# One sub's G formed three banks later, and all copies of G one place behind

## The chip, the cores and the metric

The kernel runs on the 8 cores of one Trainium2 chip, four on each of its two dies. Each core computes 64 of the 512 rows of the batch, with no exchange between cores. The metric is the device time of the slowest core, in microseconds (us).

## The reference

A recommendation tower. Every batch row looks up 64 embeddings of 16 numbers, one from each of 64 tables; that is x0 (64 fields by 16). Three layers of a compressed interaction network follow, each

```
h_next[b, n, d] = sum over i, j of  x0[b, i, d] * h[b, j, d] * W[i, j, n]
```

with 128 outputs n, starting from h = x0. The three results are summed over d, joined to 384 numbers z for each row, extended by 16 dense values, and sent through two layers with ReLU (400 to 512 to 256) and a last one to a single number. All is float32.

The third layer is only needed summed over d. So the kernel forms G[b, i, n] = sum over d of x0[b, i, d] * h2[b, n, d] first, and takes z3 from G and W2 in one product at the end.

## The kernel before, in words

**Tiling.** The 64 rows of a core times 16 values of d are 1024 columns, in two chunks (t = 0, 1) of 512. A chunk has four subs of 128 columns, that is 8 rows; subs are numbered 0 to 7 over both chunks. In a sub the second layer takes 16 places. A place is one PSUM bank of 512 numbers a partition, holding the products of the sub's h1 with W1 for four fields. Places are numbered 0 to 63 in a chunk, and 64 to 127 in the second one when counted through. There are four such banks (tps), used in turn: PE fills the bank of a place with three matmuls (fill_bank, L848), and before that waits until the place four earlier has been read.

**Who reads a bank.** Either ACT (scale_bank, L693), which multiplies four blocks by a column of x0 into y, whose sum POOL builds (add_pairs, L438); or DVE (take_bank, L574), which multiplies and adds into parts. A_SETS (line 62) says which: the places in it belong to ACT, the others to DVE. In subs 1 to 7 ACT has the odd places up to 13, and 14 or 15 in some; place 10 of a sub is DVE's, places 9 and 11 are ACT's. Sub 0 has a set of its own, with place 10 in it.

**Finishing a sub.** When the 16 places are read, the sums of POOL and DVE are joined to h2t (finish_sub): by POOL for subs 0 to 3, three places into the next sub (L461), and by DVE for the later ones, five places in (L563).

**G.** Then PE forms G of that sub (form_g, L876): it waits for h2t and for the masked x0 (xdiag), and issues five matmuls, one for z2 (in the PSUM bank side) and two for each half of G (one half in g_bank, one in side), just ahead of the fill of its place. ACT copies both halves rounded to fp32r into gsum (round_g, L709, written at L715). DVE subtracts the rounded values from G, for the rest that the rounding lost (g_rest, L557, written at L560), and has to wait for ACT's copy of the same half. The last sub's G is formed after all places, in the tail.

**What sets the order.** Every engine runs the places in one order (each_place), and the program of each engine holds constants that say ahead of which place its other work stands. An engine works strictly in that order; semaphores join the engines. The constant of interest is G_AT: counted from the start of the sub that follows, PE forms G at place G_AT = 9, ACT's round_g stands at G_AT + 2 = 11 and DVE's g_rest at G_AT + 3 = 12. Inside a place the order is, on PE: layer-0 products, G, fill; on ACT: other work (the rounding of h1 at place 29 of chunk 0 among it), round_g, the W2 rounding, the bank; on DVE: W2 and layer-0 work, finish_sub, g_rest, the bank.

**Beside it** in chunk 0 layer 0 is computed for later columns: DVE multiplies (L509, L505), ACT rounds every second product (L674), DVE subtracts (L537), PE adds into acc. Layer 0 of chunk 0's second half ends at place 27, its h1 is rounded by ACT at place 29 and split by DVE at place 30 (L543), and PE needs it from place 32. Layer 0 of chunk 1 runs over places 34 to 58. In the second chunk DVE and ACT split W2 into two parts in between (L719, L554).

**The tail.** After the last fill PE runs 18 matmuls that keep it busy (keep_warm), the first product of the top layers, G of sub 7, then z3 with 64 matmuls and the top layers.

Of the kernel before, what the change touches and what calls it, by code (L numbers as in the profile page):

```python
# [31 lines left out]
SUB = CH // P  # L32
# [22 lines left out]
KS = FIELDS // QUAD  # L55
PLACES = SUB * KS
SUBS = CHUNKS * SUB
# [50 lines left out]
FINISH_AT = 3  # L108
FINISH_V_AT = 5
FINISH_ON_V = SUB  # L110
G_AT = 9


def is_a(place):
    return place % KS in A_SETS[place // KS]
# [24 lines left out]
def sub_at(t, p, at):  # L140

    s = t * SUB + p // KS - 1
    return s if p % KS == at and s >= 0 else None


def build(nc, ins, out):
    with ExitStack() as ctx:
# [353 lines left out]
        def _(dve):  # L501
# [17 lines left out]
            def product(unit, g):  # L519
                slot, cols = ring_place(unit, g, PROD_RING), UNIT_COLS[unit]  # L520
                ring = ring_place(unit, g, ROLL)
                dve.wait_ge(roll_loaded[ring], 16 * (ring_turn(unit, g) + 1))
                if g == 0 and unit == 0:
                    dve.wait_ge(xx_copied, 1)
                elif g == 0:
                    dve.wait_ge(xx_loaded, 16 * 8)
                if unit == 0 and g < PROD_RING:
                    dve.wait_ge(first_prod_used, GROUPS)
                else:
                    dve.wait_ge(prod_used, GROUPS * unit + g - PROD_RING + 1)  # L530
                multiply(g, slot, cols, roll[:, ring, cols], xx[:] if unit else xx_half, prod_ready)

            def subtract(g):

                slot = ring_place(1, g, PROD_RING)
                dve.wait_ge(hi_ready, SPLIT.index(g) + 1)
                dve.tensor_tensor(lo[:, slot], prod[:, slot], hi[:].bitcast(F32), ALU.subtract).then_inc(lo_ready, 1)  # L537

            def split_h1(t, cols, hi_done, lo_done, z1_done, count):
                first = (t * CH + cols.start) // DIM  # L540
                samples = (cols.stop - cols.start) // DIM
                dve.wait_ge(hi_done, count)
                dve.tensor_tensor(h1_lo[:, t, cols], acc[:, cols], h1_hi[:, t, cols].bitcast(F32), ALU.subtract).then_inc(lo_done, 1)  # L543
                dve.tensor_reduce(z[:, 0, first:first + samples], acc[:, cols].rearrange("p (b d) -> p b d", d=DIM),
                                  AX_X, ALU.add).then_inc(z1_done, 1)

            def w1_rest(k):
                dve.wait_ge(w1_hi_ready, k + 1)
                dve.tensor_tensor(w1_lo[:, w1_parts[k]], w1[:, w1_parts[k]], w1_hi[:, w1_parts[k]].bitcast(F32),  # L549
                                  ALU.subtract).then_inc(w1_lo_ready, 1)  # L550

            def w2_rest(k):
                dve.wait_ge(w2_hi_ready, k + 1)
                dve.tensor_tensor(w2_part(k)[:, 1], w2_part(k, raw=True)[:, 1], w2_part(k)[:, 0].bitcast(F32),  # L554
                                  ALU.subtract).then_inc(w2_lo_ready, 1)

            def g_rest(s):  # L557
                for m in range(2):
                    dve.wait_ge(g_hi_ready, 2 * s + m + 1)
                    dve.tensor_tensor(g_half(s, m, 1), g_of(s, m).rearrange("p (b i) -> p b i", i=FIELDS),  # L560
                                      g_half(s, m, 0).bitcast(F32), ALU.subtract).then_inc(g_lo_ready, 1)

            def finish_sub(s):  # L563

                if s < FINISH_ON_V:
                    return
                dve.wait_ge(y_step, steps_before(s + 1))
                dve.wait_ge(d_done, QUAD * d_before((s + 1) * KS))
                dve.tensor_tensor(ysum[:, s % 2, 0:HALF], ysum[:, s % 2, 0:HALF],  # L569
                                  parts[:, s % 2].rearrange("p u n -> p (u n)"), ALU.add).then_inc(joined, 1)  # L570
                dve.wait_ge(joined, s - FINISH_ON_V + 1)
                dve.tensor_tensor(h2t[:, s, :], ysum[:, s % 2, 0:NF], ysum[:, s % 2, NF:2 * NF], ALU.add).then_inc(h2t_ready, 1)
# [44 lines left out]
            def place(t, p):  # L617
                if t == 0:
                    if p in W1_AT:
                        w1_rest(W1_EARLY + 1 + len(W1_BEHIND) + W1_AT.index(p))  # L620
                    if p in LATE_PROD_AT:
                        product(0, LATE_PROD_AT.index(p))
                    if p == LATE_H1_AT + 1:
                        split_h1(0, LATE, h1_hi_ready, h1_lo_ready, z1_summed, 1)
                    if p == W0_LO_AT:
                        dve.wait_ge(w0_hi_ready, 1)
                        dve.tensor_tensor(w0_lo[:], w0_split, w0_hi[:].bitcast(F32), ALU.subtract).then_inc(w0_lo_ready, 1)
                    if p in LO_AT:
                        subtract(SPLIT[LO_AT.index(p)])
                    if p in PROD_AT:  # L630
                        product(1, PROD_AT.index(p))
                    if p == H1_LO_AT:
                        split_h1(1, ALL, h1_hi_ready, h1_lo_ready, z1_summed, 2)
                if t == 1 and p in W2_LO_AT:
                    w2_rest(W2_LO_AT.index(p))
                s = sub_at(t, p, FINISH_V_AT)
                if s is not None:
                    finish_sub(s)
                s = sub_at(t, p, G_AT + 3)
                if s is not None:  # L640
                    g_rest(s)
                if not is_a(t * PLACES + p):
                    take_bank(t, p)

            each_place(place)
            finish_sub(SUBS - 1)

# [14 lines left out]
        def _(act):  # L662
            def copy_xx():

                act.wait_ge(xx_loaded, 16 * 4)
                act.activation(xx_half, xx[:, :, LATE], ACT.Copy).then_inc(xx_copied, 1)
# [81 lines left out]
            def place(t, p):  # L748
                if t == 0:
                    if p == LATE_XX_AT:  # L750
                        copy_xx()
                    if p == LATE_XCOL_AT + 2:
                        copy_xcol(0)
                    if p == LATE_H1_AT:
                        act.wait_ge(prod_used, GROUPS)
                        act.activation(h1_hi[:, 0, LATE], acc[:, LATE], ACT.Copy).then_inc(h1_hi_ready, 1)
                    if p == W0_HI_AT:
                        act.wait_ge(w0_summed, 1)
                        act.activation(w0_hi[:], w0_split, ACT.Copy).then_inc(w0_hi_ready, 1)
                    if p == XCOL_AT + 2:  # L760
                        copy_xcol(1)
                    if p in HI_AT:
                        round_hi(SPLIT[HI_AT.index(p)])
                    if p == H1_HI_AT:
                        act.wait_ge(prod_used, 2 * GROUPS)
                        act.activation(h1_hi[:, 1], acc[:], ACT.Copy).then_inc(h1_hi_ready, 1)
                if p in XDIAG_AT[t]:
                    diagonal(t, XDIAG_AT[t].index(p))
                s = sub_at(t, p, G_AT + 2)
                if s is not None:  # L770
                    round_g(s)
                if t == 1 and p in W2_HI_AT:
                    round_w2(W2_HI_AT.index(p))
                if is_a(t * PLACES + p):
                    scale_bank(t, p)
# [17 lines left out]
        def _(pe):  # L793
# [123 lines left out]
            def place(t, p):  # L917
                if t == 0:
                    if p == LATE_XCOL_AT:

                        pe.wait_ge(first_xcol, 1)
                        pe.wait_ge(xx_loaded, 16 * 4)
                        turn_x(0, range(HALF_SUB, SUB))
                    if p in LATE_L0_AT:
                        layer0(0, LATE_L0_AT.index(p))
                    if p == XCOL_AT:

                        pe.wait_ge(xcol_ready, 1)
                        pe.wait_ge(g_lo_ready, 2)
                        pe.wait_ge(xx_loaded, 16 * 8)  # L930
                        turn_x(1, range(SUB))
                    if p in L0_AT:
                        layer0(1, L0_AT.index(p))
                s = sub_at(t, p, G_AT)
                if s is not None:
                    form_g(s)
                fill_bank(t, p)

            each_place(place)

            def add_part(m, part):
# [110 lines left out]
```

## Time and profile before

| | |
|---|---|
| median of three timed runs | 204.6 us (204.18 to 205.57) |
| the profiled execution, its slowest core (core 1) | span 207.3 us |
| spans of the eight cores in it | 196.2 to 207.3 us |
| PE busy | 163.7 us (79%), 705 matmuls |
| DVE busy | 140.7 us (68%) |
| ACT busy | 109.6 us (53%) |
| POOL busy | 129.8 us (63%) |
| chain that ended last | PE 44%, DVE 21%, issue 13%, ACT 5% of the span |

The table is one execution on the slowest core; the timed runs are others. The profile gives no time for that execution other than its span. Busy shares are means over stages with different limits: the gathers and the first layer-0 pass fill the first 43 us, the places run from 43 to 172 us, the tail from there. Matmul durations overlap, since matmuls are pipelined: the step from one start to the next is what one costs.

In the rows below, a line of the timeline gives its start, its duration, the engine, the line in the code, the operation, what it writes and reads, how often (x), and in brackets how long the engine stood idle before it and for whom. A line merged from several instructions carries their joint duration.

### The profile page before, as it was taken

The numbers are of one execution on the slowest core, as the hardware profiler recorded it, in microseconds if no ns is written. First come the engines' busy times: TensorE is split into PE (matmuls) and PEld (weight loads), VectorE is DVE, ScalarE is ACT, GpSimd is POOL, SyncE is SP. The second block draws the span as 40 slices with busy tenths as digits, with TensorE's granted clock in tenths as the row PEclk, the third lists the DMA queues.
The fourth block names the chain that finished last, engine by engine and source line by source line (L and its number), as shares of the span: only waits on it lengthen the run. The fifth ranks groups of instructions, "written<-read, shape, count | busy, mean of one in ns | idle before, by whom it ended". The sixth has DMA issues, their size and how long they took to land.

```text
span 207.3 us, 2555 instructions; the slowest of 8 cores (196.2 to 207.3 us)
## 1 busy us (share of the span) xinstructions
PE 163.7 (79%) x705; PEld 121.3 (59%) x705; DVE 140.7 (68%) x346; ACT 109.6 (53%) x332; POOL 129.8 (63%) x112
## 2 busy tenths in 40 slices
PE   0093992269999999999999999988988989999200
PEld 0032781057888777567756777756855768798100
DVE  0009761236879779999996997899899989860100
ACT  0213562037847596656455798969868963602000
POOL 4778787605999899865984696885768756000000
PEclk9997599557999999999999999999999999799955
DMA  6994975660101948500003996000000420000000
GB/s 138 279 230 124 265 235 38 116 143 0 22 2 11 57 94 249 191 0 0 2 0 77 285 300 224 0 0 5 2 0 0 128 74 3 0 0 0 0 0 0
DMA packets 17758, 17.07 MB, mean 82 GB/s; under 512 B 9921, under 2 KB 12546, under 8 KB 17618
## 3 DMA queue, kind: packets, MB, share of 16 engines
q1 hardware_dynamic: 15778, 14.46, 27.9%
q10 hardware_dynamic: 944, 2.20, 4.1%
q0 software_dynamic: 1024, 0.26, 1.9%
q8 instruction: 5, 0.08, 0.1%
q14 instruction: 7, 0.06, 0.1%
HBM read 16.43 MB, written 0.49 MB: 82 GB/s over the span
## 4 chain that ended last, share of the span: by engine, by line
PE 44%; DVE 21%; issue 13%; ACT 5%; another core or an unknown queue 5%; DMA 4%; SPq 1%; POOL 0%; DVEq 0%
PE tps L795 30%; DVE parts_sb L595 9%; PE acc L795 6%; PE xx_ps L795 5%; DVE prod_sb L509 5%; DMA w_sb<-w_rows 4%; DVE gsum_sb L560 3%; ACT w_hi_sb L723 3%; ACT hi_sb L674 2%; DVE ysum_sb L569 2%; PE g_bank L795 1%; DVE w_early_sb L554 1%; DVE lo_sb L537 1%; DMA ids_sb<-row_ids 1%
## 5 line engine op out<-in xcount | busy, mean ns | idle before, releaser
L705 ACT ACTIVATE y_sb<-tps,xcol_sb 128x128 f32<-128x128 f32 x260 | 73.6, 391 | 32.9 <-PE tps L795 29.3
L456 POOL TENSOR_TENSOR ysum_sb<-ysum_sb,y_sb 128x512 f32<-128x512 f32 x49 | 69.1, 1411 | 23.5 <-ACT y_sb L705 20.1
L595 DVE SCALAR_TENSOR_TENSOR parts_sb<-tps,xcol_sb,parts_sb 128x128 f32<-128x128 f32 x236 | 65.7, 340 | 11.0 <-PE tps L795 11.0
L795 PE MATMUL tps<-w_hi_sb,h_hi_sb 128*128 128x512 f32 x128 | 56.6, 442 | 6.8 <-ACT h_hi_sb L746 5.5
L795 PE MATMUL tps<-w_hi_sb,h_lo_sb 128*128 128x512 f32 x128 | 51.6, 403 | 0.0
L795 PE MATMUL tps<-w_lo_sb,h_hi_sb 128*128 128x512 f32 x128 | 51.5, 402 | 0.0
L795 PEld LDWEIGHTS tps<-w_hi_sb,h_hi_sb 128*128 128x128 f32 x128 | 24.7, 193 | 20.0 <-ACT h_hi_sb L746 6.2
L431 POOL DMA_INDIRECT rows_sb<-tables,rows_of_sb x24 | 27.8, 1157 | 5.9 <-issue 5.1
L795 PEld LDWEIGHTS tps<-w_hi_sb,h_lo_sb 128*128 128x128 f32 x128 | 24.7, 193 | 6.2 <-DVE h_lo_sb L543 0.2
L795 PEld LDWEIGHTS tps<-w_lo_sb,h_hi_sb 128*128 128x128 f32 x128 | 24.9, 194 | 5.4 <-issue 1.0
L795 PE MATMUL acc<-prod_sb,w_sb 128*128 128x256 f32 (+1 forms) x80 | 25.4, 443 | 2.0 <-issue 1.8
L795 PEld LDWEIGHTS acc<-prod_sb,w_sb 128*128 128x128 f32 x80 | 15.3, 200 | 7.1 <-issue 4.4
L453 POOL TENSOR_TENSOR ysum_sb<-y_sb 128x512 f32<-128x512 f32 x8 | 10.3, 1289 | 9.8 <-ACT y_sb L705 9.8
L723 ACT ACTIVATE w_hi_sb<-w_sb 128x1024 fp32r<-128x1024 f32 x8 | 8.5, 1057 | 12.9 <-issue 10.7
L795 PE MATMUL tps<-w_back_sb,ident_sb 128*128 128x512 f32 x6 | 4.9, 978 | 10.9 <-DMA w_back_sb<-w_back 10.9
L600 DVE TENSOR_TENSOR w_sb<-w_sb,w_back_sb 128x1920 f32<-128x1920 f32 x1 | 2.2, 2157 | 15.8 <-issue 15.8
L509 DVE TENSOR_TENSOR prod_sb<-roll_sb,xx_sb 128x1024 f32<-128x1024 f32 x8 | 11.0, 1381 | 0.4 <-DMA roll_sb<-x_next 0.4
L549 DVE TENSOR_TENSOR w_lo_sb<-w_sb,w_hi_sb 128x1024 fp32r<-128x1024 f32 x8 | 9.7, 1212 | 0.0
L795 PEld LDWEIGHTS tps<-w_back_sb,ident_sb 128*128 128x128 f32 x6 | 1.8, 328 | 12.9 <-issue 12.9
L431 POOL DMA_INDIRECT xa_sb<-tables,rows_of_sb x8 | 7.7, 963 | 2.2 <-issue 1.9
L509 DVE TENSOR_TENSOR prod_sb<-tps,xx_sb 128x512 f32<-128x512 f32 x8 | 5.3, 688 | 4.7 <-PE acc L795 2.7
L719 ACT ACTIVATE w_early_sb<-w_early_raw_sb 128x512 fp32r<-128x512 f32 x12 | 8.1, 672 | 0.0
(92 smaller groups left out, 186.3 us busy)
## 6 DMA issues: line engine op xcount, KB each, us to landing
w_sb<-w_rows SPq DMA_DIRECT2D x8, 512.0 KB
w_early_raw_sb<-w_rows SPq DMA_DIRECT2D x12, 256.0 KB, 7.6
roll_sb<-x_next SPq DMA_DIRECT2D x8, 256.0 KB, 7.3
w_sb<-w_tiles ACTq DMA_DIRECT2D x2, 512.0 KB
w_back_sb<-w_back ACTq DMA_DIRECT2D x1, 1024.0 KB, 9.1
roll_sb<-x_late SPq DMA_DIRECT2D x8, 128.0 KB, 3.4
w_late_raw_sb<-w_rows SPq DMA_DIRECT2D x4, 256.0 KB, 4.0
roll_sb<-W_top SPq DMA_DIRECT2D x1, 768.0 KB
```

Of the source, the lines that this page charges most:

```text
L431: pool.indirect_dma_start(dst, None, ins["tables"], bass.IndirectOffsetOnAxis(ap=rows_of[:, step:step + 1].bitcast(U32), axis=0)).then_inc ...
L453: pool.tensor_tensor(total, y[:, (number - 1) % Y_RING], y[:, number % Y_RING], ALU.add).then_inc(y_step, 1)
L456: pool.tensor_tensor(total, total, y[:, number % Y_RING], ALU.add).then_inc(y_step, 1)
L509: dve.tensor_tensor(prod[:, slot, :, cols], both, x, ALU.mult).then_inc(ready, 1)
L549: dve.tensor_tensor(w1_lo[:, w1_parts[k]], w1[:, w1_parts[k]], w1_hi[:, w1_parts[k]].bitcast(F32), ALU.subtract).then_inc(w1_lo_ready, 1)
L560: dve.tensor_tensor(g_half(s, m, 1), g_of(s, m).rearrange("p (b i) -> p b i", i=FIELDS), g_half(s, m, 0).bitcast(F32), ALU.subtract).then_ ...
L569: dve.tensor_tensor(ysum[:, s % 2, 0:HALF], ysum[:, s % 2, 0:HALF], parts[:, s % 2].rearrange("p u n -> p (u n)"), ALU.add).then_inc(joine ...
L595: dve.scalar_tensor_tensor(part, bank, scale, part, ALU.mult, ALU.add).then_inc(d_done, 1)
L705: done = act.activation(y[:, number % Y_RING, u * NF:(u + 1) * NF], tps[:, p % RING, u * NF:(u + 1) * NF], ACT.Copy, scale=xcol[:, t, s % ...
L719: act.activation(w2_part(k)[:, 0], w2_part(k, raw=True)[:, 1], ACT.Copy).then_inc(w2_hi_ready, 1)
L723: act.activation(w1_hi[:, w1_parts[k]], w1[:, w1_parts[k]], ACT.Copy).then_inc(w1_hi_ready, 1)
L795: return pe.matmul(out_, weights, moving, start=start, stop=stop, skip_group_check=True)
```

## The change

G of sub 0 is formed at place 12 of the following sub (place 28 of the chunk) and no longer at 9 (place 25); the other subs keep 9. The copies of G stand one place behind the matmuls on both engines: for subs 1 to 6 at place 10, where ACT's stood at 11 and DVE's at 12; for sub 0 at place 13 (place 29), where they stood at 11 and 12 (27 and 28). The last sub is not touched.

```
-G_AT = 9
+G_AT = (12,) + (9,) * (SUBS - 1)
...
+def g_at(t, p, lag=0):
+
+    s = t * SUB + p // KS - 1
+    return s if s >= 0 and p % KS == G_AT[s] + lag else None
...
                     finish_sub(s)
-                s = sub_at(t, p, G_AT + 3)
+                s = g_at(t, p, 1)
                 if s is not None:
                     g_rest(s)
...
                     diagonal(t, XDIAG_AT[t].index(p))
-                s = sub_at(t, p, G_AT + 2)
+                s = g_at(t, p, 1)
                 if s is not None:
                     round_g(s)
...
                         layer0(1, L0_AT.index(p))
-                s = sub_at(t, p, G_AT)
+                s = g_at(t, p)
                 if s is not None:
                     form_g(s)
```

## Rows read from the trace of the kernel before

**Rows 1.** Spans of cores: span, mean granted clock.

```profile
core 1: 207.3 us, clock 0.915
...
core 4: 206.5 us, clock 0.803
core 5: 202.0 us, clock 0.809
```

**Rows 2.** Windows, core 1: stretch, length, busy PE, PEld, DVE, ACT, POOL, clock, DMA.

```profile
80.00:108.00 28.00, 27.63 (x108) 18.90 (x105) 27.34 (x54) 16.64 (x49) 21.76 (x16) 1.00 0.21 62
...
138.00:152.00 14.00, 12.66 (x54) 9.38 (x54) 13.40 (x39) 11.25 (x39) 10.06 (x8) 1.00 0.01 2
```

**Rows 3.** Chain of waits, core 1: start, length, what.

```profile
106.79 1.55 DVE lo_sb L537
...
144.80 3.77 PE tps L795 x15
```

**Rows 4.** Timeline of DVE, core 1, around G of sub 4.

```profile
141.30 1.11 DVE L595 SCALAR_TENSOR_TENSOR parts_sb<-tps,xcol_sb,parts_sb 128x128 f32<-128x128 f32 x4
142.34 0.73 DVE L560 TENSOR_TENSOR gsum_sb<-g_bank,gsum_sb 128x256 fp32r<-128x256 f32 x1
...
143.64 2.14 DVE L595 SCALAR_TENSOR_TENSOR parts_sb<-tps,xcol_sb,parts_sb 128x128 f32<-128x128 f32 x8
```

**Rows 5.** Timeline of ACT, core 1, first copy of G of sub 4.

```profile
141.20 0.65 ACT L715 ACTIVATE gsum_sb<-g_bank 128x256 fp32r<-128x256 f32 x1
```

**Rows 6.** Timeline of PE, core 1, first matmuls of fills 94 and 96.

```profile
142.72 0.40 PE L795 MATMUL tps<-w_hi_sb,h_hi_sb 128*128 128x512 f32 x1
...
144.80 0.51 PE L795 MATMUL tps<-w_hi_sb,h_hi_sb 128*128 128x512 f32 x1 [0.53 <-DVE parts_sb L595]
```

**Rows 7.** Timeline of ACT, core 1, first copy of G of sub 3.

```profile
127.43 0.65 ACT L715 ACTIVATE gsum_sb<-g_bank 128x256 fp32r<-128x256 f32 x1
```

**Rows 8.** Timeline of DVE, core 1, around G of sub 3.

```profile
128.11 0.76 DVE L560 TENSOR_TENSOR gsum_sb<-g_bank,gsum_sb 128x256 fp32r<-128x256 f32 x1
...
129.41 2.16 DVE L595 SCALAR_TENSOR_TENSOR parts_sb<-tps,xcol_sb,parts_sb 128x128 f32<-128x128 f32 x8
```

**Rows 9.** Timeline of PE, core 1, first matmul of fill 80.

```profile
130.59 0.50 PE L795 MATMUL tps<-w_hi_sb,h_hi_sb 128*128 128x512 f32 x1
```

**Rows 10.** Timeline of DVE, core 1, first subtraction of G of sub 6.

```profile
170.40 0.76 DVE L560 TENSOR_TENSOR gsum_sb<-g_bank,gsum_sb 128x256 fp32r<-128x256 f32 x1
```

**Rows 11.** Timeline of PE, core 1, fill 126 and the warming matmuls.

```profile
171.22 0.40 PE L795 MATMUL tps<-w_hi_sb,h_hi_sb 128*128 128x512 f32 x1
...
172.62 2.30 PE L795 MATMUL acc<-w_hi_sb 128*128 128x256 f32 x18
```

**Rows 12.** Timeline of DVE, core 1, the product ahead of G of sub 1.

```profile
90.30 1.27 DVE L509 TENSOR_TENSOR prod_sb<-roll_sb,xx_sb 128x1024 f32<-128x1024 f32 x1
```

**Rows 13.** Timeline of ACT, core 1, first copy of G of sub 1.

```profile
92.57 0.62 ACT L715 ACTIVATE gsum_sb<-g_bank 128x256 fp32r<-128x256 f32 x1
```

**Rows 14.** Timeline of DVE, core 1, bank 58, ahead of G of sub 2.

```profile
114.14 1.13 DVE L595 SCALAR_TENSOR_TENSOR parts_sb<-tps,xcol_sb,parts_sb 128x128 f32<-128x128 f32 x4 [2.06 <-PE tps L795]
```

**Rows 15.** Timeline of PE, core 1, first matmul of fill 28.

```profile
74.77 0.40 PE L795 MATMUL tps<-w_hi_sb,h_hi_sb 128*128 128x512 f32 x1
```

**Rows 16.** Timeline of DVE, core 1, its waits around G of sub 0.

```profile
73.45 1.13 DVE L595 SCALAR_TENSOR_TENSOR parts_sb<-tps,xcol_sb,parts_sb 128x128 f32<-128x128 f32 x4 [0.95 <-PE tps L795]
...
77.75 1.12 DVE L595 SCALAR_TENSOR_TENSOR parts_sb<-tps,xcol_sb,parts_sb 128x128 f32<-128x128 f32 x4 [0.16 <-PE tps L795]
...
80.30 1.61 DVE L509 TENSOR_TENSOR prod_sb<-roll_sb,xx_sb 128x1024 f32<-128x1024 f32 x1 [0.39 <-DMA roll_sb<-x_next]
```

**Rows 17.** Timeline of PE, core 4, the first matmuls of G of sub 0.

```profile
65.49 0.59 PE L795 MATMUL side<-mask_sb,h2t_sb 128*128 128x8 f32 x2 [2.41 <-POOL h2t_sb L471]
```

**Rows 18.** Windows, 60 to 80 us: core 4, then core 5.

```profile
60.00:80.00 20.00, 17.59 (x56) 12.42 (x55) 10.38 (x30) 8.21 (x28) 14.10 (x13) 0.65 0.73 149
...
60.00:80.00 20.00, 20.00 (x76) 14.74 (x75) 17.07 (x43) 11.97 (x40) 17.59 (x15) 0.81 0.61 152
```

More of the change, by code:

```diff
@@ L110 @@
 FINISH_ON_V = SUB
-G_AT = 9
+G_AT = (12,) + (9,) * (SUBS - 1)
 def is_a(place):
@@ L143, in sub_at, with g_at @@
     return s if p % KS == at and s >= 0 else None
+def g_at(t, p, lag=0):
+    s = t * SUB + p // KS - 1
+    return s if s >= 0 and p % KS == G_AT[s] + lag else None
 def build(nc, ins, out):
@@ L638, in place @@
                     finish_sub(s)
-                s = sub_at(t, p, G_AT + 3)
+                s = g_at(t, p, 1)
                 if s is not None:
@@ L768, in place @@
                     diagonal(t, XDIAG_AT[t].index(p))
-                s = sub_at(t, p, G_AT + 2)
+                s = g_at(t, p, 1)
                 if s is not None:
@@ L933, in place @@
                         layer0(1, L0_AT.index(p))
-                s = sub_at(t, p, G_AT)
+                s = g_at(t, p)
                 if s is not None:
```

## The prediction

> **What bounds the kernel now.** I read the cores first. Core 1 is the slowest, 207.3 us; core 5 of the other die takes 202.0 [rows 1]. The median of the three timed runs is 204.6, so the profiled execution stands 2.7 us above it; I work out a difference on core 1's trace and add it to either number. Next I read the windows of core 1 by stage. DVE is busy 27.34 of 28 us while layer 0 runs its second pass, and 13.40 of 14 in the second chunk; the granted clock is 1.00 in both, the 2.4 GHz level [rows 2]. So no engine is slowed there, and DVE has next to no room.
>
> The chain of waits says who sets the end there. Until about 80 us it runs through PE. Then it passes to DVE for the whole second pass of layer 0 and comes back to PE only after a subtraction of DVE at 106.79. In the second chunk each sub repeats one loop: DVE takes its banks, a release by DVE lets PE fill five more banks (15 matmuls, 3.77 us, that is 0.75 a bank), DVE takes the last of them and finishes the sub, and PE forms the next G from it [rows 3]. So a delay of DVE in either stretch, or of a fill that waits for DVE, is a delay of the end.
>
> **The change part by part.** For subs 1 to 6 PE's place for G stays. ACT's first copies move from place 11 to place 10, but place 10 belongs to DVE in these subs, and nothing else of ACT lies between; ACT still does bank 9 and then the copies. That edit costs and gains nothing: ACT's program order is the same. DVE's subtractions move from behind bank 10 to ahead of it (before bank 12 becomes before bank 10). They wait for ACT's copies, which wait for ACT's bank 9, and behind them in DVE's order now stands bank 10, which PE needs back for fill 14. This is the change; I cost it sub by sub, from the old and the new order on the same rows.
>
> *Sub 4.* DVE is free for it at 141.30; there bank 90 ran, and the G subtractions followed at 142.34 and took 1.30, to 143.64 [rows 4]. ACT's first copy starts at 141.20 and lasts 0.65 [rows 5], so the subtractions can start at 141.89: DVE stands 0.6 us. They end at 143.2; bank 90 is free 1.1 later, at 144.3. Fill 94 started at 142.72 and fill 96 at 144.80 [rows 6]. Fill 94 now starts at 144.35, and two banks of 0.75 put fill 96 at 145.85: **+1.05**. From fill 96 the loop of rows 3 goes on unchanged, so the next sub is that much later.
>
> *Sub 5* has the same rows 14.2 us on, with a little slack behind them: **+0.9**.
>
> *Sub 3.* ACT's copy starts at 127.43 and lasts 0.65, so it is there at 128.08; the subtractions started at 128.11 already [rows 7, 8]. They keep their time, but DVE idles ahead of them, and bank 74 moves behind them, to 129.41, where bank 76 was. Fill 78 must wait to 130.55, and fill 80, which started at 130.59 [rows 9], goes to 132.05: **+1.45**.
>
> *Sub 6*, the same: the subtractions start at 170.40 as before [rows 10] and bank 122 goes behind them, to 171.7, free at 172.85. Fill 126 had started at 171.22; fill 127 ends and the 18 warming matmuls start at 172.62 [rows 11], and with fill 126 late they start near 174.3: **+1.7**, straight into the last G and the tail.
>
> *Sub 1.* After the product that starts at 90.30 DVE now waits for ACT, which first rounds that same product and then copies G at 92.57, 0.62 long. So DVE stands from 91.55 to 93.2 where it had bank 42 to do; the rest of its order only swaps [rows 12, 13]. DVE has no room in this stretch [rows 2], so nothing takes it up: **+1.6**.
>
> *Sub 2.* DVE waits 2.06 us for PE there, ahead of bank 58 [rows 14]. The subtractions move into that wait and bank 58 out of it by about as much: **0**.
>
> *Sub 0.* Here G's five matmuls themselves move from place 25 to place 28 and the copies behind them. PE's work up to fill 28 is the same sum, so fill 28 still starts at 74.77 [rows 15]. Fills 25 to 27 come some 0.85 us sooner, and DVE's 0.95 us wait before bank 26 goes. But bank 28 still comes behind G, and DVE has nothing to do from 73.5 until about 75.5; the 1.3 us of subtractions that filled that gap come later. DVE's waits from here to its first product were 0.95, 0.16 and 0.39 [rows 16], 1.5 in all; the new one is 2.0: **+0.5**. Its bounds are 0 (the rows for that product land later) and 1.3 (nothing of the subtraction is hidden). ACT's copies now stand behind its rounding of h1, which comes earlier for it, and DVE's lower half of h1 about 1 us later, still only some 0.3 us behind PE's need at fill 32; that delay lies beside the DVE chain.
>
> No DMA moves; SP's loads of w2 follow the layer-0 steps, 2 us later with them, while ACT's copies of w2 move as well. POOL's adds run after ACT's banks, not after G; each sub's POOL result is due before DVE's finish, which is later too.
>
> The sum is 0.5 + 1.6 + 0 + 1.45 + 1.05 + 0.9 + 1.7 = **7.2 us**: 214.5 against core 1's own 207.3, **211.8** against the median. The terms of subs 3 to 6 repeat a pattern and I trust them to a third; with sub 0's bounds the likeliest case has its own range of 209.5 to 213.8.
>
> One rule speaks of more. In the second chunk a wait of PE of 0.53 us [rows 6] stands beside a granted clock of 1.00 [rows 2], while on core 4 the wait of 2.41 us for POOL's h2t [rows 17] was followed by a mean of 0.65 over 60 to 80 us, with the 1.2 GHz level in it [rows 18]. The new waits of about 1.6 us before fills 78, 94, 110 and 126 lie between. The Trainium skill, page "TensorE: Matmul & The Clock Gate", section "A second HAM failure mode: psum-queue depth-cycling", tells of a kernel whose cycling through PSUM banks lets PE idle often enough that the clock swings between its two levels. By that rule the sum would grow as in the third rival; here the rows show it so far only for waits of 2 us.
>
> **The rivals.**
> *Fewer, about 208.* The timed runs' slowest core may be one of those that wait at the first G, as core 4 does: 2.41 us of wait and 20 matmuls fewer than core 5 in the same 20 us [rows 17, 18]; at core 5's 0.26 us each that is 5.3 us in all. With G three fills later PE has three fills to do in that wait, so such a core gains most of 5.3 and pays some 7: +2. Then a core without the wait, like core 5, sets the end at 202.0 + 6.7. Against it: core 1, the slowest here, has no such wait.
> *Faster, about 200.* Same place and price, but the later swaps are hidden behind a PE that is late on its own. The waiting cores drop by 5.3 and the end falls to the next core, 4.5 us lower (206.5 to 202.0 [rows 1]). It decides if the slowest core waits over 2 us at place 25 and fills 78, 94, 110 and 126 do not wait. Against it: on the slowest core each of these fills does, by the order of the ring.
> *More, about 217.* The clock falls in the new waits. From core 4, 5.3 less the wait of 2.41 gives 2.9 us for one fall; one to three of them in the four subs add 3 to 9.
> *Nothing, 204 to 206.5.* The move does not do what it says: ACT's order is the same, DVE only swaps two pieces of work, and the ring gives the time back before the next G. For it: DVE idles for PE in subs 2, 3 and 6. Against it: PE needs bank 10 four fills on.
>
> **How the numbers follow.** The sum as worked out 0.56; fewer 0.17; more 0.12; nothing 0.09; faster 0.06. About 1%, 2 us, is what a measurement of this kernel can tell from no change. So faster by over 1% 0.06, within 1% 0.09, slower 0.85. The range runs from 207.5, which takes in most of "fewer", to 216, the lower part of "more"; what is left out is about 0.2.
>
> **What would show it.** In the changed trace DVE waits for ACT's copy ahead of the subtractions in subs 1, 3, 4, 5 and 6 (0.6 to 2.3 us, where only the last G had such a wait), PE waits over 1 us for a DVE bank at fills 78, 94, 110 and 126, and the second chunk's loops are 1 us longer each. Sub 1 is right if DVE shows about 1.6 us of new wait near 92 and the chain's step at 106.79 comes 2 us later. Sub 0 is right if its first product comes 0.5 us later than 80.30. The prediction is wrong if these fills do not wait, if the first G's place was worth more than the rest, or if the granted clock falls in the second chunk.

## The result, and the profile after

The changed kernel takes 211.8 us (median of five runs, 209.9 to 216.6) against 204.6 (five runs, 204.0 to 206.0). The ratio of the runs compared is 1.028, with a 95% interval of 1.020 to 1.036, that is +5.7 us of 204.6 (4.0 to 7.4). It is slower, inside the range of the forecast. The two of its five runs that can be compared took 209.9 and 210.9 us.

The spans of three cores of the changed kernel, with the mean granted clock:

```profile
core 1: 208.6 us, clock 0.934
...
core 3: 205.1 us, clock 0.955
...
core 5: 197.0 us, clock 0.965
```

Core 1 is the slowest again, but its span grew by only 1.3 us [rows 1]. Two things that vary between executions hide the rest: core 1 begins its first fill at 45.44 instead of 43.35, and its last store (0.2 KB) lands in 6.3 us instead of 12.8. So I compare stretches inside a trace, from one event of PE to the next (and the start of DVE's first product after G of sub 0). In the execution of before the cores of the second die took longer at a granted clock near 0.80; ratios and the runs called comparable leave out executions in which a die is slowed or that lie far above the fastest of their kernel, and the table is core 1's, whose mean clock over the places was 0.98 in both.

| stretch of core 1 (us) | before | after | difference | predicted |
|---|---|---|---|---|
| first fill to the first product after G of sub 0 | 36.95 | 37.35 | +0.4 | +0.5 |
| from there to G of sub 1 | 8.12 | 7.77 | −0.35 | 0 |
| G of sub 1 to G of sub 2 (holds sub 1's copies) | 21.93 | 24.63 | +2.7 | +1.6 |
| G of sub 2 to G of sub 3 | 14.16 | 13.97 | −0.2 | 0 |
| G of sub 3 to G of sub 4 | 13.65 | 15.00 | +1.35 | +1.45 |
| G of sub 4 to G of sub 5 | 14.21 | 15.11 | +0.9 | +1.05 |
| G of sub 5 to G of sub 6 | 14.31 | 15.47 | +1.16 | +0.9 |
| G of sub 6 to the last G | 9.50 | 10.64 | +1.14 | +1.7 |
| **first fill to the last G** | **132.83** | **139.93** | **+7.1** | **+7.2** |
| tail, last G to the issue of the store | 17.92 | 16.54 | −1.4 | 0 |

The marks of the lower rows are the starts of PE's first matmul of each G (mask_sb, h2t_sb). For G of sub 4 and of sub 5 those are, before, on PE of core 1 (start, duration, ..., wait in brackets):

```profile
138.16 0.39 PE L795 MATMUL side<-mask_sb,h2t_sb 128*128 128x8 f32 x2 [1.03 <-DVE h2t_sb L572]
...
152.37 0.39 PE L795 MATMUL side<-mask_sb,h2t_sb 128*128 128x8 f32 x2 [1.02 <-DVE h2t_sb L572]
```

and after, on the same core, with PE's fill 94 between them:

```profile
144.15 0.39 PE L801 MATMUL side<-mask_sb,h2t_sb 128*128 128x8 f32 x2 [0.99 <-DVE h2t_sb L578]
...
150.30 0.50 PE L801 MATMUL tps<-w_hi_sb,h_hi_sb 128*128 128x512 f32 x1 [1.46 <-DVE parts_sb L601]
...
159.26 0.39 PE L801 MATMUL side<-mask_sb,h2t_sb 128*128 128x8 f32 x2 [1.02 <-DVE h2t_sb L578]
```

The loop is 14.21 us, then 15.11. PE's waits at G itself are the same; the new wait is the one at fill 94, 1.46 us, and the old one of 0.53 at fill 96 [rows 6] is gone: together the 0.9. Who makes it late is read on DVE of the changed kernel, core 1:

```profile
147.86 0.75 DVE L566 TENSOR_TENSOR gsum_sb<-g_bank,gsum_sb 128x256 fp32r<-128x256 f32 x1 [0.49 <-ACT gsum_sb L721]
148.51 0.71 DVE L566 TENSOR_TENSOR gsum_sb<-side,gsum_sb 128x256 fp32r<-128x256 f32 x1
149.12 1.12 DVE L601 SCALAR_TENSOR_TENSOR parts_sb<-tps,xcol_sb,parts_sb 128x128 f32<-128x128 f32 x4
```

and it stands in the chain of waits of that core (start, length, what), which in this loop of before held one subtraction of G, ahead of bank 92, and nothing of ACT:

```profile
146.16 1.14 ACT y_sb L711 x4
147.31 0.53 ACT gsum_sb L721
147.86 0.51 DVE gsum_sb L566
...
149.22 1.04 DVE parts_sb L601 x4
150.30 5.17 PE tps L801 x21
```

ACT's bank 89, its copy of G, DVE's two subtractions, then bank 90, and only then PE's fill 94, which needs bank 90 and nothing of G. Before, bank 90 went first and covered ACT's copy [rows 4, 5]. Summed over the core, DVE waits for ACT's copies and PE waits for DVE's banks (us in total, times, longest):

```profile
DVE gsum_sb L566 <- ACT gsum_sb L721: 9.4, 7, 2.3
```

```profile
PE tps L801 <- DVE parts_sb L601: 6.3, 6, 1.5
```

Before these were 0.5 us in one wait and 1.3 us in three. Four of the six waits of PE are those at fills 78, 94, 110 and 126 (1.45 to 1.46 us each).

### The profile page after: what moved, and what is told of

It is laid out like the page before. It is cut to its first block, busy times and chain, and to the rows that moved or that the text cites. A ratio compares the mean times of both kernels' runs of the same rounds, so it can differ in the third digit from the quotient of the medians.

```text
span 208.6 us, 2555 instructions; the slowest of 8 cores (197.0 to 208.6 us)
## 1 busy us (share of the span) xinstructions
PE 162.8 (78%) x705; PEld 119.6 (57%) x705; DVE 141.9 (68%) x346; ACT 109.3 (52%) x332; POOL 128.0 (61%) x112
## 4 chain that ended last, share of the span: by engine, by line
PE 45%; DVE 26%; ACT 8%; another core or an unknown queue 6%; DMA 6%; issue 4%; ACTq 1%; DVEq 0%
PE tps L801 27%; PE acc L801 10%; DVE parts_sb L601 8%; DMA w_end_sb<-w_end 6%; DVE gsum_sb L566 5%; DVE prod_sb L515 5%; PE xx_ps L801 4%; ACT y_sb L711 4%; PE g_bank L801 2%; ACT hi_sb L680 2%; DVE h2t_sb L578 2%; ACT gsum_sb L721 2%; DVE ysum_sb L575 2%; DVE lo_sb L543 2%
## 5 line engine op out<-in xcount | busy, mean ns | idle before, releaser
L462 POOL TENSOR_TENSOR ysum_sb<-ysum_sb,y_sb 128x512 f32<-128x512 f32 x49 | 66.3, 1354 | 29.9 <-ACT y_sb L711 26.9
L459 POOL TENSOR_TENSOR ysum_sb<-y_sb 128x512 f32<-128x512 f32 x8 | 11.4, 1427 | 13.1 <-ACT y_sb L711 13.1
L566 DVE TENSOR_TENSOR gsum_sb<-g_bank,gsum_sb 128x256 fp32r<-128x256 f32 x8 | 6.0, 744 | 9.4 <-ACT gsum_sb L721 9.4
L801 PE MATMUL acc<-prod_sb,w_end_sb 64*128 64x256 f32 (+1 forms) x6 | 3.0, 593 | 9.6 <-DVE prod_sb L511 9.6
```

The costliest lines, as they stand in the source:

```text
L459: pool.tensor_tensor(total, y[:, (number - 1) % Y_RING], y[:, number % Y_RING], ALU.add).then_inc(y_step, 1)
L462: pool.tensor_tensor(total, total, y[:, number % Y_RING], ALU.add).then_inc(y_step, 1)
L801: return pe.matmul(out_, weights, moving, start=start, stop=stop, skip_group_check=True)
```

## The experiments

**Theory A**: the loss is DVE's order. The subtractions of G, one DVE bank earlier, wait for ACT's copy, and the bank queued behind them goes back to PE late. **Rivals**: sub 0's later G carries part of it; the earlier place on ACT does; or the clock falls in PE's new waits. Each edit is against the changed kernel. All need one preparation: the distance behind G becomes a tuple by sub, ACT_LAG for ACT and DVE_LAG for DVE, (1,) * SUBS in the changed kernel, read as `G_AT[s] + lag[s]`. The stretch below is always first fill to last G, on cores that began to fill late (after 42 us), none of which waited for POOL at the first G, as core 1 above. For them it is 132.65 and 132.83 before (cores 0 and 1) and 139.1 to 139.9 after (cores 3 and 1).

### DVE's subtractions of subs 1 to 6 put back

```
+DVE_LAG = (1,) + (3,) * (SUBS - 1)
```

> Only DVE's subtractions of subs 1 to 6 go back ahead of bank 12; the first sub's new place and ACT's new place stay. Theory A (the loss is DVE's order, G's subtractions ahead of bank 10): on a core of full clock the stretch from PE's first fill to the forming of the last G falls from 140.1 us to 132.9 plus the 0.4 of the first sub, 133.3; time 0.995 to 1.01 of the kernel before. Rival B (the first sub's later G and copies carry the loss): it stays near 139 to 140, time 1.025 to 1.03. Rival C (the difference is mostly the start of the slowest core, not the places): the stretch is as before within 1 us, and the time falls anywhere.

Stretch 132.29 (core 5); the five last loops are 14.15, 13.64, 14.19, 14.29 and 9.49, those of before. Median 201.9 us (4 runs) against 204.6 (7), ratio 0.999 (0.975 to 1.022). Both groups of waits are back, here on core 5:

```profile
DVE gsum_sb L569 <- ACT gsum_sb L724: 0.5, 1, 0.5
```

```profile
PE tps L804 <- DVE parts_sb L604: 1.3, 3, 0.5
```

ACT's edit and sub 0's move are still in this kernel. So neither carries the loss; DVE's order does. The timed runs are too few to show it, and the stretch and the loops carry it.

### Sub 0 put back alone

```
-G_AT = (12,) + (9,) * (SUBS - 1)
+G_AT = (9,) * SUBS
+ACT_LAG = (2,) + (1,) * (SUBS - 1)
+DVE_LAG = (3,) + (1,) * (SUBS - 1)
```

> Only the first sub goes back (G at place 25, copies at 27 and 28); subs 1 to 6 stay as changed. Theory A: the stretch from first fill to last G is 139.7 us on a core of full clock that does not wait at the first G (0.4 less than as changed), time 1.025 to 1.035 of the kernel before. Rival B: it falls to about 133, time 1.00. On cores that start early, PE's wait for POOL's h2t at the first G grows from up to 4.8 us to about 7, by the three fills of 0.75 us that no longer stand ahead of it.

Stretch 139.3, 139.6 and 140.3 (cores 4, 5, 7), loops 13.98, 15.01, 15.12, 15.47 and 10.64: the whole loss without sub 0's move. Median 212.1 us (4 runs), with no ratio formed; its one comparable run took 207.8, the two of the kernel before 200.0 and 202.8. The early cores, with waits of 1.96 to 5.17 us at the first G, have stretches of 144.1 to 147.5; in the changed kernel those with such a wait (1.36 to 4.78 us) have 141.2 to 146.2 (cores 2, 4, 6, 7). On late cores the first product comes 35.7 to 36.6 us after the first fill here and 36.55 and 37.35 in the changed kernel, some 0.8 later in the mean. But G of sub 1 comes 44.4 to 44.8 us after it here and 44.3 and 45.1 in the changed kernel: by then no cost of the move is left to be seen.

### DVE's order of subs 3 to 6 alone, in the kernel before

```
-G_AT = (12,) + (9,) * (SUBS - 1)
+G_AT = (9,) * SUBS
+ACT_LAG = (2,) * SUBS
+DVE_LAG = (3, 3, 3) + (1,) * (SUBS - 3)
```

> The kernel before, with DVE's subtractions ahead of bank 10 in subs 3 to 6 only. Theory A, added up from the changed trace's own loops (1.35 + 0.90 + 1.16 + 1.25): stretch from first fill to last G 132.9 + 4.7 = 137.6 us on a core of full clock, time 1.02 of the kernel before. If the losses do not add up but are given back from sub to sub, 134 to 135 and a time of 1.005 to 1.01.

Stretch 137.07 (core 7), +4.3; the loops of the second chunk are the changed kernel's (15.02, 15.11, 15.48, 10.65) and sub 1's is before's (21.91). Median 207.9 us (4 runs), ratio 1.021 (0.983 to 1.060), an interval that holds 1. By the stretch this is the second chunk's part, and it adds up by itself. The wait at the first G, which the rivals "fewer" and "faster" were built on, is large on early cores here, PE of core 3:

```profile
63.78 0.60 PE L807 MATMUL side<-mask_sb,h2t_sb 128*128 128x8 f32 x2 [7.64 <-POOL h2t_sb L483]
```

### DVE's order of sub 1 alone, in the kernel before

```
-G_AT = (12,) + (9,) * (SUBS - 1)
+G_AT = (9,) * SUBS
+ACT_LAG = (2,) * SUBS
+DVE_LAG = (3, 1) + (3,) * (SUBS - 2)
```

> The kernel before, with DVE's subtractions ahead of bank 10 in sub 1 only. Theory A (the sub's own order, DVE's wait for ACT and what it pushes): the stretch from the forming of sub 1's G to that of sub 2's is 24.6 us as in the changed kernel (21.9 before), on cores without a wait at the first G; all later loops as before (14.15, 13.65, 14.2, 14.3, 9.5); stretch from first fill to last G 132.9 + 2.4 = 135.3. If only DVE's 1.6 us of wait counted and the rest came from the first sub's move, it would be 23.5 and 134.5. Time 1.005 to 1.015 of the kernel before.

From G of sub 1 to G of sub 2, PE of core 1:

```profile
88.02 0.28 PE L807 MATMUL side<-mask_sb,h2t_sb 128*128 128x8 f32 x2
...
112.65 0.28 PE L807 MATMUL side<-mask_sb,h2t_sb 128*128 128x8 f32 x2
```

24.63 us, the changed kernel's to the hundredth, against 21.93: sub 1's swap alone makes all of its 2.7 us there. The stretch, 133.68, was 1.6 short of the expected one, since this core's first product came at 35.5 us instead of 36.9 and the piece from it to G of sub 1 took 7.72 instead of 8.12. Median 209.9 us (6 runs), ratio 1.020 (0.999 to 1.042).

### ACT's copy ahead of its bank

```
+ACT_LAG = (0,) * SUBS
```

> As changed, but ACT copies G ahead of its bank 9 and not behind it, so DVE no longer waits for the copy, while bank 10 still stands behind the subtractions. If the loss is DVE's wait for ACT's copy: subs 3 and 6 lose nothing, sub 1 nothing, subs 4 and 5 keep 0.5 us each, sub 0 its 0.4; stretch 133 to 135 us, time 1.00 to 1.01. If the loss is that bank 10 comes free later, whoever waits: stretch 138 to 140, time 1.02 to 1.03.

This keeps DVE's early place but lets ACT copy G before bank 9 instead of behind it. Stretch 132.4 (cores 5 and 7), a little less than expected; loops 13.38, 13.28, 14.57, 15.04 and 9.06. Median 204.5 us (4 runs), ratio 1.013 (0.982 to 1.044). DVE's and PE's waits on core 5:

```profile
DVE gsum_sb L569 <- ACT gsum_sb L724: 1.0, 2, 0.5
```

```profile
PE tps L804 <- DVE parts_sb L604: 2.2, 3, 0.9
```

So the loss as a whole hangs on DVE's wait for the copy: without it, the earlier place of the subtractions costs nothing in sum. By subs it is a balance. Subs 2, 3 and 6 are even shorter than before (by 0.8, 0.4 and 0.4), as their subtractions now fill DVE's waits for PE; subs 4 and 5 stay 0.4 and 0.7 longer (the next run shows what sub 5's is), and sub 1 0.8 on these cores.

### Each sub at its better place

```
+ACT_LAG = (0,) * SUBS
+DVE_LAG = (1, 3, 1, 1, 3, 3, 1, 1)
```

> The first sub as changed; ACT copies G ahead of its bank 9 everywhere; DVE subtracts ahead of bank 10 in subs 2, 3 and 6, where the run with ACT first showed a gain, and ahead of bank 12 in subs 1, 4 and 5, where it did not. Theory A (each sub is its own account): loops 13.4, 13.3, 14.2, 14.3, 9.05, and first fill to last G 132.9 - 0.8 - 0.4 - 0.45 = 131.3 us or a little less on a core without a wait at the first G; time 0.985 to 0.995 of the kernel before. If gains of one sub are eaten by the next, 132.5 to 133 and 0.995 to 1.00.

Stretch 132.00 (core 3), where 131.3 was expected: subs 1 and 4 are back at 21.91 and 14.21, but sub 5 stays at 15.05. Median 203.7 us (11 runs) against 204.5 (13), ratio 0.999 (0.990 to 1.008): no change. In sub 5 a subtraction of W2 takes twice its 0.69 us of before; DVE of core 3, and POOL beside it:

```profile
159.43 1.45 DVE L566 TENSOR_TENSOR w_early_sb<-w_early_raw_sb,w_early_sb 128x512 fp32r<-128x512 f32 x1
```

```profile
156.16 4.16 POOL L468 TENSOR_TENSOR ysum_sb<-ysum_sb,y_sb 128x512 f32<-128x512 f32 x3 [1.55 <-ACT y_sb L717]
```

POOL's adds end at 160.32, some 0.9 us into it. This is the whole 0.75 us of sub 5: in the next run and its repeat the same subtraction takes 0.67 to 0.69 us on all eight cores and sub 5's loop 14.27 to 14.31, and with sub 5's copy behind ACT's bank (further below) 1.09 to 1.13 and 14.72 to 14.76, so the loop is longer by what the subtraction is. That ACT's earlier copy brought the two together was not tested by itself.

### DVE's subtractions parted

```
+ACT_LAG = (0,) * SUBS
+DVE_LAG = ((1, 3, 1, 1, 3, 3, 1, 1), (1, 3, 1, 1, 5, 5, 1, 1))
...
-            def g_rest(s):
-                for m in range(2):
+            def g_rest(s, halves_of=(0, 1)):
+                for m in halves_of:
...
-                s = g_at(t, p, 1)
-                if s is not None:
-                    g_rest(s)
+                for m in range(2):
+                    s = g_at(t, p, DVE_LAG[m])
+                    if s is not None:
+                        g_rest(s, (m,))
```

> As the run with the best places, and in subs 4 and 5 DVE's two subtractions are parted: the first half ahead of bank 12, the second ahead of bank 14. PE's wait for bank 12 before the first fill of the next sub was 0.53 us in sub 4. If that wait is what bounds the loop, bank 12 comes free 0.65 us sooner and the loops of subs 4 and 5 fall from 14.2 and 14.3 to 13.7 to 13.9; if DVE's sum of work bounds it, they stay.

In subs 4 and 5 one half is subtracted ahead of bank 12 and the other ahead of bank 14, so that a bank goes back to PE between them. From G of sub 4 to G of sub 5, PE of core 2:

```profile
136.72 0.39 PE L808 MATMUL side<-mask_sb,h2t_sb 128*128 128x8 f32 x2 [0.99 <-DVE h2t_sb L584]
...
150.40 0.39 PE L808 MATMUL side<-mask_sb,h2t_sb 128*128 128x8 f32 x2 [0.86 <-DVE h2t_sb L584]
```

13.68 us, 0.5 less than before; sub 5 takes 14.29. PE's waits for banks of DVE fall to one of 0.6 us. Stretch 130.65, 2.1 less than before. Median 201.7 us (5 runs) against 204.5; its one comparable run took 201.7, the five of the kernel before 202.7 to 204.3.

> The run with parted halves once more, timed in more rounds, since sub 5 was slower with ACT's copies behind its bank (14.75 against 14.29 us) and this is so far the shortest sum of loops. First fill to last G 130.5 us on a core that starts late, 2.2 less than before; if the late cores set the end, 0.985 to 0.995 of the kernel before; if what sets it is when a core starts, within its interval of 1.

The same kernel once more: stretch 130.46 (core 1), the same loops, median 201.0 us (7 runs, 198.9 to 204.4) against 205.9 (11 runs); the comparable ones took 198.9 and 199.5 against 201.4 and 202.0. The shorter stretch was seen twice. No ratio could be formed in either comparison, so that it beats the kernel before in total time is likely but not settled.

### Three that settled little

Sub 0's G later still, with e6's places:

```
+G_AT = (15,) + (9,) * (SUBS - 1)
+ACT_LAG = (0,) * SUBS
+DVE_LAG = (0, 3, 1, 1, 3, 3, 1, 1)
```

> As the run with the best places, but the first sub's G stands at place 31, three further back, with its copies at 31 too. On cores that start early PE's wait for POOL's h2t falls by three fills, some 2.1 us (from up to 4.8 to up to 2.7, and to none where it was under 2), and first product of layer 0's second pass comes at 38 us after the first fill and no longer at 40. On cores that start late, nothing within 0.5 us, unless the copies at place 31 delay h1's lower half for fill 32.

The late core has a stretch of 131.38 and 37.1 us to its first product, where the two kernels with G at place 28 in the same batch have 37.4 and 37.3; early cores need 37.1 to 40.5 us to it, with waits up to 1.24, where those two needed 37.1 to 41.8, with waits up to 1.58. Too near to tell. Median 205.0 us (4 runs).

The parted kernel with sub 5's copy again behind ACT's bank:

```
+ACT_LAG = (0, 0, 0, 0, 0, 1, 0, 0)
```

> As the run with parted halves, with sub 5's ACT copies back behind ACT's bank, since ACT first cost 0.75 us there. Each loop its own account: 13.4, 13.3, 13.7, then 13.8 to 14.3 for sub 5 (14.3 as before if the w2 subtraction of DVE there still runs into an add of POOL, 1.45 us long and not 0.69), 9.05; first fill to last G 130.2 to 130.7 us on a core that does not wait at the first G, 2.2 to 2.6 less than before; time 0.98 to 0.99 of the kernel before.

A miss: sub 5 takes 14.75 us, more than the 14.29 with the copy ahead of the bank, since the subtraction of W2 takes 1.1 us and not 0.7. Stretch 130.94, median 202.6 us (7 runs) against 204.7 (17). Then the same with sub 0's G at place 31:

```
+G_AT = (15,) + (9,) * (SUBS - 1)
```

> As its neighbour in this call, with the first sub's G and copies at place 31. On cores that start late the stretch is the same within 0.4 us; on cores that start early up to 2 us less. If the end is set by late cores, the time is its neighbour's within 0.5%; if by early ones, up to 1% less.

Stretch 130.97, median 203.2 us (12 runs), ratio 0.996 (0.989 to 1.004): no measurable gain over the kernel before.

## Why the prediction was right, and where its steps missed

**The mechanism** held: DVE waits for ACT's copy ahead of the subtractions in subs 1 to 6, PE waits 1.45 us at fills 78, 94, 110 and 126, and putting DVE's order back takes all of it away.

**ACT's edit at nothing**: right, by the kernel that keeps it and has the times of before.

**Sub 0, +0.5**: the first product does come 0.4 later on core 1, and DVE's new wait there is 2.03 us where 2.0 was worked out. But the way to G of sub 1 gives 0.35 of it back, which the sum did not hold; on late cores G of sub 1 stands 43.2 to 45.1 us after the first fill with G of sub 0 at place 25 and 44.3 to 45.1 with it at place 28, and the run with DVE's order put back keeps the move, and its stretch is no longer than that of the kernel before. So the term measures close to nothing.

**Subs 3, 4 and 5**: 1.35, 0.9 and 1.16 for 1.45, 1.05 and 0.9. Sub 5 holds a piece that was not costed: a subtraction of W2 runs into an add of POOL and takes 1.32 us, where it took 0.69. Sub 2 gained 0.2 where nothing was put down.

**Sub 6, +1.7, was mis-sized: +1.14.** Fill 126 itself came 1.6 us later in its loop, as worked out. But behind the last fill stand only the warming matmuls and the first top-layer product. PE had waited 0.23 us for DVE between the two, and this wait is gone; and from that product to G it took 1.03 us before (175.15 to 176.18) and 0.84 after (184.53 to 185.37). Together 0.4 of the delay was given back before the last G.

**Sub 1, +1.6, was mis-sized: +2.7.** The wait that was costed is there to the hundredth, 1.63 us. What failed is that "the rest of its order only swaps": DVE's lower half of a layer-0 product (lo_sb), which stood ahead of the subtractions of G, now stands behind them, and PE, which did not wait for it before, waits 2.10 us. That was put at nothing. PE of core 1, after:

```profile
99.18 0.73 PE L801 MATMUL acc<-lo_sb,w_hi_sb 128*128 128x512 f32 x2 [2.10 <-DVE lo_sb L543]
```

So PE fills the next bank late, ACT reads it late and rounds the next layer-0 product late, and DVE waits 0.39 us for that; the chain of waits of core 1 runs through these in this order. Then DVE's next subtraction takes longer, too. After, on DVE of core 1:

```profile
95.33 0.74 DVE L566 TENSOR_TENSOR gsum_sb<-g_bank,gsum_sb 128x256 fp32r<-128x256 f32 x1 [1.63 <-ACT gsum_sb L721]
...
103.86 2.22 DVE L543 TENSOR_TENSOR lo_sb<-prod_sb,hi_sb 128x1024 fp32r<-128x1024 f32 x1 [0.39 <-ACT hi_sb L680]
```

and on POOL of that core:

```profile
101.92 3.07 POOL L462 TENSOR_TENSOR ysum_sb<-ysum_sb,y_sb 128x512 f32<-128x512 f32 x2 [3.88 <-ACT y_sb L711]
```

Before, the same subtraction on DVE and the same adds on POOL were:

```profile
99.65 1.23 DVE L537 TENSOR_TENSOR lo_sb<-prod_sb,hi_sb 128x1024 fp32r<-128x1024 f32 x1
```

```profile
97.44 4.59 POOL L456 TENSOR_TENSOR ysum_sb<-ysum_sb,y_sb 128x512 f32<-128x512 f32 x2 [1.22 <-ACT y_sb L705]
```

DVE's subtraction reads two operands from SBUF. Now it starts while POOL's second add runs, to 104.99, and takes 2.22 us: the 1.13 until then and about 1.1 for itself. Before, POOL's second add started 0.16 us after DVE's subtraction; POOL's pair stretched to 4.59 us and DVE kept its 1.23. The Trainium skill, page "SBUF — State Buffer", section "SBUF: two separate sides", says that a DVE operation with two SBUF inputs and a GpSimd (POOL) operation that reads SBUF lock the same ports against each other, and whichever starts first holds them to its end. The trace agrees: 2.22 or 1.23 us by who was first. With the 0.39 us of wait for ACT, that is 1.4 us beside the 1.63, 3.0 in all: the chain's step at 106.79, for which 2 us were forecast, does come 3.0 later in this loop. That subtraction then takes 1.23 us and not 1.54, which leaves the 2.7.

**The tail, taken as unchanged, was 1.4 us shorter on core 1.** PE and the granted clock in ten microseconds of the z3 product, core 1 (stretch, length, busy PE, PEld, DVE, ACT, POOL, clock, DMA), before and after:

```profile
177.00:187.00 10.00, 9.55 (x65) 8.91 (x64) 7.05 (x12) 3.02 (x6) 0.00 (x0) 0.83 0.00 0
```

```profile
186.00:196.00 10.00, 9.56 (x77) 8.76 (x74) 6.84 (x12) 3.02 (x6) 0.00 (x0) 1.00 0.00 0
```

Before, part of it ran at the 1.2 GHz level; after, all of it at 2.4 GHz, and the 64 matmuls of z3 take 7.93 us instead of 9.26, which is nearly all of the 1.4. Ahead of that, from the end of the warming matmuls to the first of z3, 4.33 us passed before and 3.69 after. Over the runs, the short tail of about 16.5 us goes with this order in sub 6 (DVE's subtractions early, ACT's copy behind its bank): 21 of 24 cores of such kernels against 29 of 76 of the others (of before only the first die). That is an association, and not one by kernel alone: in the execution of before z3 takes 7.93 us on cores 2 and 3, and in the changed one 9.36 on core 2. So it is not shown that the change shortens the tail; why the clock held is open.

So on core 1 the places cost +7.1 and the tail gave 1.4 back: +5.7. That this is the ratio of the timed runs to the tenth is chance, as its interval is 4.0 to 7.4. So is the median of 211.8, equal to the forecast, as the comparable runs took 209.9 and 210.9. And that the places sum to 7.1 where 7.2 was forecast is partly luck: the terms missed by −0.6 to +1.1 us, and the misses cancel.

**The rivals.** "More" did not happen: PE now waits 1.45 us in every sub of the second chunk, and the clock stays at its upper level, windows of core 1 of the changed kernel:

```profile
80.00:108.00 28.00, 25.37 (x99) 17.23 (x99) 25.89 (x55) 14.69 (x45) 19.45 (x15) 1.00 0.22 72
138.00:152.00 14.00, 11.55 (x51) 8.52 (x50) 12.80 (x36) 10.53 (x35) 10.22 (x8) 1.00 0.01 2
```

The rule on cycling through PSUM banks, from the Trainium skill's page "TensorE: Matmul & The Clock Gate", section "A second HAM failure mode: psum-queue depth-cycling", would have made these loops longer; this trace does not show it. The clock was lower only around longer waits. In the window from 60 to 80 us of the changed kernel, which holds the first G, it was 1.00 on the five cores that waited there for 1.36 us or not at all, and 0.91, 0.82 and 0.83 on those that waited 3.55, 3.88 and 4.78 us; the last is core 2:

```profile
60.00:80.00 20.00, 15.77 (x54) 11.06 (x54) 11.90 (x27) 9.26 (x31) 17.39 (x17) 0.83 0.60 155
```

"Fewer" and "faster" assumed that three fills would take the place of the wait at the first G. They do not, on four of the eight cores after; PE of core 2:

```profile
64.08 0.60 PE L801 MATMUL side<-mask_sb,h2t_sb 128*128 128x8 f32 x2 [4.78 <-POOL h2t_sb L477]
```

What may be true of them: where PE waits there, the first product comes 37.8 to 46.1 us after the first fill in the kernels with place 25 (42.6 in the mean, the second die of before left out) and 38.1 to 42.2 in those with place 28 (40.0), in different executions. But in the changed kernel those cores began 11 us or more earlier than core 1 and ended 5.6 us or more before it. In the run with DVE's order of subs 3 to 6 alone, such a core (core 4, a wait of 6.53 us) did end last, 0.4 us after the late one.

## What to carry to other kernels

Before a piece of work is moved ahead on an in-order engine, look at what it waits for and at what then stands behind it: here a subtraction that waits for another engine's copy held up the release of a buffer that has nothing to do with it, and five subs of six lost 0.9 to 2.7 us by it. Either let the copy come ahead of the other engine's own bank, or leave the work behind the release; and a long piece can be parted around one. Compare cores by stretches that start at an event inside the trace, when starts differ by more than the effect.

## What the runs showed that was not expected

The time at which a core begins its first fill differs by up to 16 us between cores and executions (31 to 47 us), though the kernels do not differ up to there; this is more than the effect. In 7 of the 13 profiled executions the core that began last was the slowest, and in the other six it was within 1.5 us of it.

The store of 0.2 KB at the end landed in 12.8 us in one execution and in 6.3 in another.

DVE's subtraction of two SBUF operands took 1.23 us or 2.22, and one of 0.69 us took 1.45, by what POOL was doing when it began. Where more than 0.2 us of POOL's add was left, 67 times in the 13 executions, the one of 1.23 us took that rest and 1.08 to 1.40 us more.

A granted clock of 1.00 was kept through waits of PE of 1.46 us in each sub of the second chunk, while on core 1 the z3 product ran at a mean of 0.83 in the kernel before and 1.00 in the changed one, though PE is busy just ahead of it in both and waits 0.45 and 0.44 us.
